# Neighbour sum of a graph network: three and four counted tiles of a group in turn, and four PSUM banks in the crossing ring

## The chip, the cores and the metric

The kernel runs on one core of a Trainium2 chip, in one launch. The metric is the device time of the whole kernel in microseconds (us): median 13698.49 of three runs (13697.69 to 13705.43).

## The reference

Four graph layers run one after the other on 12,500 nodes with 32 features and 212,500 edges that are sorted by their destination. The change lies in the third of them, which sums over each node's neighbours:

```python
msgs = x[edge_src]
summed = jax.ops.segment_sum(msgs, edge_dst, num_segments=n)
cnt = jax.ops.segment_sum(jnp.ones_like(edge_dst, dtype=x.dtype), edge_dst, num_segments=n)
neigh_mean = summed / jnp.maximum(cnt, 1.0)[:, None]
h = jnp.concatenate([x, neigh_mean], axis=1)
return jax.nn.relu(h @ W + b)
```

The stage under study computes `summed`; a row of ones beside it gives the count.

## The kernel before

`stage_neighbour_sum` is one stage of the program, with a barrier of all engines behind it. The edges lie in tiles of 128; eight tiles (J = 8) are a group, and there are NG = 208 groups, taken two at a time: 104 pairs, four groups (U = 4) in each of 52 trips of a loop. Since the edges are sorted by destination, all destinations of one tile lie in a window of WT = 16 nodes; a matrix `place` (edge by place in the window, 0 or 1) says where each edge goes. A second pass would take up edges outside that window; the trace shows one pass.

The eight tiles of a group are treated in two ways.

- Five are fetched (FETCHED = 5). GpSimd issues one indirect DMA for each tile (L465), which gathers the 128 source rows into `n_got`. TensorE multiplies them with `place` into a column block of `n_out` (L644).
- Three are counted (COUNTED = 3), with no gather at all. VectorE builds two matrices of zeros and ones by comparison: `n_owner` (L572, edge by row of the source) and `n_hot` (L574, edge by 100 blocks times 16 places, fp16). TensorE multiplies them (L629) in four parts of 400 columns; such a part is called a chunk below, and a tile of this kind a slot. The result says how often each source node goes to each place. ScalarE copies it out of PSUM into `n_kept` as bf16 (L494). TensorE then multiplies the node features, split into three bf16 terms (96 columns of weights), with `n_kept`, in 100 accumulated matmuls per pair (L603, `fold`), whose moving side has SLOTS * WT = 6 * 16 = 96 columns. A small matmul against ones gives the counts (L640).

A pair has 6 slots and so CHUNKS = 24 chunks. TensorE's order of work is written out: at chunk i it waits for the slot's matrices (`selected`, only at the first of four) and for a free bank of the ring (`moved_out`, RING = 6 banks), multiplies the chunk, and then does four or five of the hundred folds of the pair before. After the last chunk it does, for the first and then the second group (`half` 0 and 1), the matmuls L640 and L644, and says so in `summed`.

VectorE takes each group in turn: it waits for `summed` of the same half of the pair before, builds `place` (L564), and then for each counted tile `n_owner`, `n_hot` and two or three additions of the finished `n_out` of an earlier pair into `agg` (L524). There is one `n_owner` and one `n_hot` for each r = 0, 1, 2, used by both groups of a pair. ScalarE writes the indices of the next pair (L473) when the pair before is summed, then empties the chunks. GpSimd waits for those indices and issues 10 gathers per pair.

Of the kernel before, what the change touches and what calls it, by code (L numbers as in the profile page):

```python
# [6 lines left out]
I32 = mybir.dt.int32  # L7
F16 = mybir.dt.float16
BF16 = mybir.dt.bfloat16
ALU = mybir.AluOpType  # L10
# [4 lines left out]
P = 128  # L15
J = 8
GROUP = P * J
U = 4
# [10 lines left out]
T = NG * J  # L29
# [369 lines left out]
def stage_neighbour_sum(nc, ctx, table, h, agg, iota_c, idx_all, rel_all, base_all, passes_all):  # L399
# [2 lines left out]

    m_ = Maker(nc, ctx)
    COUNTED, FETCHED = 3, J - 3
    TERMS = 3 * C
    PARTS = 4
    PA = NB // PARTS
    RING = 6  # L410
    SLOTS = 2 * COUNTED
    CHUNKS = SLOTS * PARTS
    PAIRS = NG // 2
    ROUND = 1.5 * 2 ** 23
    idx = [m_.sb(f"n_idx{b}", [P, FETCHED], I32) for b in range(U)]
    got = [m_.sb(f"n_got{b}", [P, FETCHED, P]) for b in range(U)]
    place = [m_.sb(f"n_place{b}", [P, J, WT]) for b in range(2)]
    hot = [m_.sb(f"n_hot{r}", [P, NB * WT], F16) for r in range(COUNTED)]
    owner = [m_.sb(f"n_owner{r}", [P, P], F16) for r in range(COUNTED)]
    kept = [m_.sb(f"n_kept{b}", [NP, NB, SLOTS * WT], BF16) for b in range(2)]  # L420
    terms = m_.sb("n_terms", [NP, NB, TERMS], BF16)
    places = m_.sb("n_places", [P, NB, WT], F16)
    rows = m_.sb("n_rows", [P, P], F16)
    steps16 = m_.sb("n_steps16", [P, NB])
    key = m_.sb("n_key", [P, NG, COUNTED])
    level = m_.sb("n_level", [P, NG, COUNTED])
    part = m_.sb("n_part", [P, NG, COUNTED])
    sel = m_.sb("n_sel", [P, NG, COUNTED])
# [16 lines left out]
    def column(slot):  # L445
        return slot * WT

    def fetched_column(half, j):
        return (SLOTS + half * FETCHED + j) * WT

    with nc.Block() as block:
        @block.gpsimd
        def _(pool):
            for b in range(U):
                pool.memset(got[b][:, :, C:TERMS], 0.0).then_inc(cleared, 1)
                pool.memset(got[b][:, :, TERMS:P], 1.0).then_inc(cleared, 1)
            pool.memset(ones[:, :], 1.0).then_inc(cleared, 1)
            pool.memset(kept[1][:, :, :], 0.0).then_inc(cleared, 1)
            with pool.Fori(0, passes_of(pool)) as p:
                with pool.Fori(0, TRIPS) as it:  # L460
                    for b in range(U):
                        pool.wait_ge(indexed, (p * TRIPS + it) * U + b + 1)
                        pool.sem_inc(started, 1)
                        for j in range(FETCHED):
                            pool.indirect_dma_start(  # L465
                                out=got[b][:, j, 0:C], out_offset=None, in_=table[:, :],
                                in_offset=bass.IndirectOffsetOnAxis(ap=idx[b][:, j:j + 1], axis=0))\
                                .then_inc(gathered[b], 16)

        @block.scalar  # L470
        def _(act):
            def index(slot, group):
                act.activation(idx[slot][:, :], idx_all[:, bass.ds(group * J, FETCHED)], ACT.Copy).then_inc(indexed, 1)  # L473

            for b in range(2):
                act.activation(idx[b][:, :], idx_all[:, J * b:J * b + FETCHED], ACT.Copy).then_inc(indexed, 1)
            act.activation(terms[:, :, 0:C], h[:, :, :], ACT.Copy).then_inc(split, 1)
            act.wait_ge(blank, 1)
            act.activation(agg[:, NB * C:AGG], zero[:, 0:1].broadcast_to([P, AGG - NB * C]), ACT.Copy).then_inc(blank, 1)
            for n in range(1, 3):  # L480
                act.wait_ge(left, n)
                act.activation(terms[:, :, C * n:C * n + C], rest, ACT.Copy).then_inc(split, 1)
            with act.Fori(0, passes_of(act)) as p:
                with act.Fori(0, TRIPS) as it:
                    for q2 in range(2):
                        pair = act.snap((p * TRIPS + it) * 2 + q2)
                        act.wait_ge(summed, pair * 2 + 2)
                        for half in range(2):
                            index((2 * q2 + 2 + half) % U, it * U + 2 * q2 + 2 + half)
                        act.wait_ge(folded, pair + p + 1)  # L490
                        for i in range(CHUNKS):
                            slot, k = divmod(i, PARTS)
                            act.wait_ge(crossed, pair * CHUNKS + i + 1 + CHUNKS // 2)
                            act.activation(kept[q2][:, PA * k:PA * k + PA, column(slot):column(slot) + WT],  # L494
                                           crossing[i % RING][0:NP, 0:PA * WT].rearrange("p (a n) -> p a n", n=WT),
                                           ACT.Copy).then_inc(moved_out, 1)

        @block.vector
        def _(dve):
            chain = Chain(dve, setup)  # L500
            counted = lambda all_: all_[:, 0:T].rearrange("p (g j) -> p g j", j=J)[:, :, FETCHED:J]

            def whole(x):

# [13 lines left out]

            def add(b, half, t, count, start):

                col = fetched_column(half, t) if t < FETCHED else column(half * COUNTED + t - FETCHED)
# [31 lines left out]
            with dve.Fori(0, passes_of(dve)) as p:  # L553
                with dve.Fori(0, TRIPS) as it:
                    for q2 in range(2):
                        pair = dve.snap((p * TRIPS + it) * 2 + q2)
                        before = dve.snap((pair + 2 * p) * (2 * J) + J)
                        for half in range(2):
                            b = 2 * q2 + half
                            group = dve.snap(it * U + b)  # L560
                            m = dve.snap(pair * 2 + half + 1)
                            start = starts(group)
                            dve.wait_ge(summed, m)
                            dve.tensor_tensor(place[half][:, :, :], bc(nodes_row[:, :], [P, J, WT], 1),  # L564
                                              bc(rel_all[:, bass.ds(group * J, J)], [P, J, WT], 2), ALU.is_equal)\
                               .then_inc(placed, 1)
                            if half == 0:
                                dve.wait_ge(folded, pair + p + 1)
                            for r in range(COUNTED):
                                tile = bass.ds(group, 1)  # L570
                                dve.wait_ge(crossed, (m - 1) * (COUNTED * PARTS) + PARTS * (r + 1))
                                dve.tensor_scalar(owner[r][:, :], rows[:, :], sel[:, tile, r], None, ALU.is_equal)\  # L572
                                   .then_inc(selected, 1)
                                dve.tensor_scalar(hot[r][:, :], places[:, :, :].rearrange("p a n -> p (a n)"),  # L574
                                                  key[:, tile, r], None, ALU.is_equal).then_inc(selected, 1)
                                for t in range(J * r // COUNTED, J * (r + 1) // COUNTED):
                                    add(q2, half, t, before + (half * J + t), start[t])
                for n in range(2):
                    for half in range(2):
                        last = dve.snap((p * (PAIRS + 2) + PAIRS + n) * (2 * J) + J)  # L580
# [18 lines left out]
        def _(pe):  # L599
# [13 lines left out]
            pe.wait_ge(ready, 1)  # L613
            pe.sem_inc(summed, 2)
            pe.sem_inc(moved_out, RING)
            pe.sem_inc(crossed, CHUNKS // 2)
            with pe.Fori(0, passes_of(pe)) as p:
                with pe.Fori(0, TRIPS) as it:
                    for q2 in range(2):
# [14 lines left out]
                        for half in range(2):  # L634
                            b = 2 * q2 + half
                            pe.wait_ge(placed, pair * 2 + half + 1)
                            pe.wait_ge(gathered[b], use * (16 * FETCHED))
                            for r in range(COUNTED):
                                col = column(half * COUNTED + r)
                                pe.matmul(out[q2][TERMS:P, col:col + WT], ones[:, :], place[half][:, FETCHED + r, :],  # L640
                                          start=True, stop=True)
# [1562 lines left out]
```

## Time and profile before

| | us |
|---|---|
| median of the runs | 13698.49 |
| the profiled execution, its own time | 13698.05 |
| its span, first to last instruction | 13695.9 |
| TensorE (PE) busy in the span | 10672.5 (78%) |
| ScalarE (ACT) busy | 9914.0 (72%) |
| GpSimd (POOL) busy | 9523.5 (70%) |
| VectorE (DVE) busy | 7445.4 (54%) |

The neighbour sum begins at about 5607 us of the span and ends at about 7020 us. The shares of the table are means over all stages. PE's busy time is modelled from overlapping matmuls, so the distances from start to start say more than the durations. The granted clock of TensorE has two levels, 1.2 and 2.4 GHz; 1.00 in a view means the upper.

### The profile page before, as it was taken

How to read it: one execution, taken by the hardware profiler on the slowest of the kernel's cores; microseconds unless marked ns; L12 is line 12 of the kernel's file. 1: busy time of each engine (PE TensorE's matmuls, PEld its weight loads, DVE VectorE, ACT ScalarE, POOL GpSimd, SP SyncE). 2: the span in 40 equal slices, each digit the busy share in tenths (PEclk: the TensorE clock that was granted, in tenths of full speed). 3: DMA queues.
4: the chain of work that ended last, by engine and by line, in shares of the span. 5: the costliest groups of instructions: out<-in, count | busy, mean ns of one | idle time of the engine just before them, and what ended most of it. 6: DMA issues, size and time to landing. Idle time of an engine off the chain costs nothing. (4 is left out here: it accounts for less than half of the span.)

```text
span 13695.9 us, 312547 instructions
## 1 busy us (share of the span) xinstructions
PE 10672.5 (78%) x79641; PEld 6218.9 (45%) x79641; DVE 7445.4 (54%) x21679; ACT 9914.0 (72%) x37173; POOL 9523.5 (70%) x9002
## 2 busy tenths in 40 slices
PE   1888888799999999799976666667666667666666
PEld 1444444445555555588863333334333334333333
DVE  4888888866666666555543333334333334333333
ACT  3444444466666666577759888886888886988887
POOL 1666666567777777577747777775777775777775
PEclk5999999999999999799979999998999998999998
DMA  3333333233333333100001111111111111111110
GB/s 115 69 69 68 68 69 69 60 46 44 44 44 44 44 44 41 32 12 12 12 16 21 21 21 21 21 20 23 21 21 21 21 21 21 21 21 21 21 21 21
DMA packets 989769, 487.13 MB, mean 36 GB/s; under 512 B 662198, under 2 KB 928902, under 8 KB 987908
## 3 DMA queue, kind: packets, MB, share of 16 engines
q0 software_dynamic: 426368, 147.29, 9.5%
q1 hardware_dynamic: 502370, 209.22, 6.3%
q10 hardware_dynamic: 60960, 129.78, 3.4%
q8 instruction: 31, 0.51, 0.0%
q14 instruction: 40, 0.33, 0.0%
HBM read 412.95 MB, written 72.58 MB: 35 GB/s over the span
## 5 line engine op out<-in xcount | busy, mean ns | idle before, releaser
L724 POOL DMA_INDIRECT got_s<-table,idx_s x4992 | 4767.7, 955 | 1603.2 <-issue 1483.9
L768 ACT ACTIVATE xk_s<-got_s,bas_s 128x32 f32<-128x32 f32 x19968 | 4421.0, 309 | 370.6 <-DMA got_s<-table,idx_s 357.5
L880 PE MATMUL cross_s<-spot_s,xk_s 128*128 128x256 f32 x9984 | 3450.4, 438 | 1532.4 <-ACT xk_s L768 1320.0
L880 PEld LDWEIGHTS cross_s<-spot_s,xk_s 128*128 128x128 f32 x9984 | 1623.8, 201 | 3284.8 <-issue 1761.5
L783 DVE TENSOR_TENSOR agg<-agg,out_s 128x16 f32 x5040 | 819.9, 163 | 3773.6 <-PE out_s L838 3767.6
L1581 POOL DMA_INDIRECT sums_d<-sc_acc,sc_row x1248 | 2075.0, 1663 | 701.4 <-issue 359.3
L1725 PE MATMUL sc_bank<-sc_wide,sc_owner 128*128 128x512 f32 (+1 forms) x5880 | 2296.1, 548 | 46.2 <-DVEq L1657 42.6
L1027 POOL DMA_INDIRECT p_got<-table,p_idx x1672 | 1600.3, 957 | 804.0 <-issue 478.6
L817 DVE TENSOR_TENSOR spot_s<-bas_s,place_s 128x256 f32<-128x256 f32 x4992 | 2079.1, 417 | 2.6
L1605 ACT ACTIVATE sc_wide<-sc_hot,sc_msg 128x100 f32<-128x100 f32 x6656 | 1827.2, 456 | 0.0
L1725 PEld LDWEIGHTS sc_bank<-sc_wide,sc_owner 128*128 128x128 f32 x5880 | 1086.2, 190 | 1265.9 <-issue 1251.3
L736 ACT ACTIVATE kept_s<-cross_s 128x512 f32<-128x512 f32 x2496 | 1455.8, 583 | 271.4 <-PE cross_s L880 271.3
L1172 DVE TENSOR_TENSOR p_prod<-p_ys,p_hid 128x1024 f32<-128x1024 f32 x1248 | 1469.1, 1219 | 55.3 <-PE p_ys L1329 4.6
L465 POOL DMA_INDIRECT n_got<-table,n_idx x1040 | 1061.2, 1020 | 321.9 <-issue 313.0
L838 PE MATMUL out_s<-kept_s,wt_s 128*32 128x128 f32 x20160 | 809.3, 310 | 497.9 <-ACT kept_s L736 494.3
L494 ACT ACTIVATE n_kept<-n_crossing 125x400 bf16<-125x400 f32 x2496 | 1038.2, 562 | 52.6 <-PE n_crossing L629 19.6
L838 PEld LDWEIGHTS out_s<-kept_s,wt_s 128*32 128x32 f32 x20160 | 606.8, 122 | 764.8 <-issue 760.0
L629 PE MATMUL n_crossing<-n_hot,n_owner 128*128 128x400 f16 x2496 | 901.0, 361 | 51.5 <-DVE n_hot L574 50.2
L603 PE MATMUL n_out<-n_kept,n_terms 125*96 125x96 bf16 x10500 | 937.5, 217 | 0.0
L603 PEld LDWEIGHTS n_out<-n_kept,n_terms 125*96 125x96 bf16 x10500 | 860.8, 134 | 146.9
L1329 PE MATMUL p_ys<-p_stk,p_wy 32*128 32x256 f32 x9984 | 716.8, 401 | 268.3 <-DVE p_prod L1172 214.8
L1339 PE MATMUL p_sums<-p_prod,p_adder 128*32 128x512 f32 x5008 | 668.8, 606 | 95.6 <-DMA p_wy<-wy_laid_d 95.6
(297 smaller groups left out, 10483.0 us busy)
## 6 DMA issues: line engine op xcount, KB each, us to landing
p_hid<-hid_d ACTq DMA_DIRECT2D x209, 512.0 KB
sc_line<-srcf_d SPq DMA_DIRECT2D x209, 384.0 KB
got_s<-table,idx_s POOLq DMA_INDIRECT x4992
bas_s<-basis_d SPq DMA_DIRECT2D x624, 80.0 KB
p_win<-table SPq DMA_DIRECT2D x1680, 2.0 KB
p_got<-table,p_idx POOLq DMA_INDIRECT x1672
sc_win<-table SPq DMA_DIRECT2D x1664, 2.0 KB
sums_d<-sc_acc,sc_row POOLq DMA_INDIRECT x1248
```

The costliest lines, as they stand in the source:

```text
L603: ins = pe.matmul(out[b][0:TERMS, 0:SLOTS * WT], terms[:, a, :], kept[b][:, a, :], start=(a == 0), stop=(a == NB - 1))
L724: pool.indirect_dma_start(out=got[b][:, j, :], out_offset=None, in_=table[:, :], in_offset=bass.IndirectOffsetOnAxis(ap=idx[b][:, j:j + 1] ...
L736: act.activation(kept[s][:, :, 2 * r * WT:2 * (r + 1) * WT], cross[r][:, :, :, :].rearrange("p k t n -> p k (t n)"), ACT.Copy).then_inc(mo ...
L768: ins = act.activation(xk[s][:, j, k, :], got[b][:, j, :], ACT.Copy, scale=bas[b][:, j, k:k + 1])
L817: dve.tensor_tensor(spot[s][:, j, :, :], bc(bas[b][:, j, 4:20], [P, K12, WT], 2), bc(place[s][:, j, :], [P, K12, WT], 1), ALU.mult).then_i ...
L838: ins = pe.matmul(out[s][C * q:C * q + C, 0:J * WT], wt[:, 4 * i + q, :], kept[s][:, 4 * i + q, :], start=(i == 0), stop=(i == K12 // 4 - 1))
L880: ins = pe.matmul(cross[j // 2][:, :, j % 2, :], xk[s][:, j, :, :].rearrange("p k c -> p (k c)"), spot[s][:, j, :, :].rearrange("p k n -> ...
L1027: pool.indirect_dma_start(out=got[b][:, j, 0, :], out_offset=None, in_=table[:, :], in_offset=bass.IndirectOffsetOnAxis(ap=idx[b][:, j:j + ...
L1172: dve.tensor_tensor(prod[(b + r) % 2][:, 2 * k:2 * k + 2, :].rearrange("p q (s n) -> p q s n", s=2), ys[:, 2 * k:2 * k + 2, :].rearrange(" ...
L1581: pool.indirect_dma_start(out=sums_d[k][:, :], out_offset=bass.IndirectOffsetOnAxis(ap=row[b][:, j:j + 1], axis=0), in_=acc[b][:, j, :], i ...
L1605: ins = act.activation(wide[b % 2][i][:, :, c], hot[b % 2][i][:, :], ACT.Copy, scale=msg[b % 2][:, SENT + i, c:c + 1])
L1725: ins = pe.matmul(bank[n][:, 0:width], owner[slot][i][:, :], wide[s][i][:, :, :].rearrange("p b c -> p (b c)")[:, 512 * n:512 * n + width] ...
```

## The change

Of the two groups of a pair the first keeps three counted tiles and five fetched ones, the second gets four counted and four fetched. A pair then has 7 slots and 28 chunks in place of 6 and 24, 9 gathers in place of 10, and folds of 112 columns in place of 96. There is a fourth `n_owner` and `n_hot`. The arrays `key`, `level`, `part` and `sel` have four columns per group instead of three. The ring has four banks, so that 28 chunks are a whole number of rounds; 24 were with six. The waits are counted anew for slots that are no longer alike in both halves.

```diff
-    COUNTED, FETCHED = 3, J - 3
+    COUNTED = (3, 4)
+    FETCHED = tuple(J - c for c in COUNTED)
+    FEW = J - max(COUNTED)
...
-    RING = 6
-    SLOTS = 2 * COUNTED
+    RING = 4
+    SLOTS = sum(COUNTED)
     CHUNKS = SLOTS * PARTS
...
-    hot = [m_.sb(f"n_hot{r}", [P, NB * WT], F16) for r in range(COUNTED)]
-    owner = [m_.sb(f"n_owner{r}", [P, P], F16) for r in range(COUNTED)]
+    hot = [m_.sb(f"n_hot{r}", [P, NB * WT], F16) for r in range(J - FEW)]
+    owner = [m_.sb(f"n_owner{r}", [P, P], F16) for r in range(J - FEW)]
...
-    key = m_.sb("n_key", [P, NG, COUNTED])
+    key = m_.sb("n_key", [P, NG, J - FEW])
...
-                        for j in range(FETCHED):
+                        for j in range(FETCHED[b % 2]):
                             pool.indirect_dma_start(
...
-                            act.wait_ge(crossed, pair * CHUNKS + i + 1 + CHUNKS // 2)
+                            act.wait_ge(crossed, pair * CHUNKS + i + 1 + CHUNKS)
...
-                            for r in range(COUNTED):
+                            for r in range(COUNTED[half]):
                                 tile = bass.ds(group, 1)
-                                dve.wait_ge(crossed, (m - 1) * (COUNTED * PARTS) + PARTS * (r + 1))
-                                dve.tensor_scalar(owner[r][:, :], rows[:, :], sel[:, tile, r], None, ALU.is_equal)\
+                                t = FETCHED[half] + r - FEW
+                                used = PARTS * (slot_of(1 - half, r) + 1) + half * CHUNKS if r < COUNTED[1 - half] else CHUNKS
+                                dve.wait_ge(crossed, pair * CHUNKS + used)
+                                dve.tensor_scalar(owner[r][:, :], rows[:, :], sel[:, tile, t], None, ALU.is_equal)\
...
-                                for t in range(J * r // COUNTED, J * (r + 1) // COUNTED):
-                                    add(q2, half, t, before + (half * J + t), start[t])
+                                for n in range(J * r // COUNTED[half], J * (r + 1) // COUNTED[half]):
+                                    add(q2, half, n, before + (half * J + n), start[n])
...
-                            r = slot % COUNTED
+                            r = slot if slot < COUNTED[0] else slot - COUNTED[0]
...
-                            for r in range(COUNTED):
+                            for r in range(COUNTED[half]):
...
-                            for j in range(FETCHED):
+                            for j in range(FETCHED[half]):
```

## Rows read from the trace of the kernel before

**Rows 1.** Busy time by engine over the stage's loop, granted clock, DMA

```profile
core 0: us, PE busy (x) PEld busy (x) DVE busy (x) ACT busy (x) POOL busy (x), PEclk, DMA share, GB/s
5640.00:7000.00 1360.00, 1321.72 (x16142) 1155.71 (x16141) 781.05 (x3104) 1064.31 (x2691) 1043.35 (x1026) 0.92 0.07 12
```

**Rows 2.** Waits in the same stretch: total us, times, longest

```profile
POOL n_got L465 <- issue: 309.1, 1013, 0.6
PEld n_crossing L629 <- ACT n_kept L494: 37.8, 42, 1.0
PE n_crossing L629 <- DVE n_hot L574: 31.6, 40, 0.9
POOL n_got L465 <- ACT n_idx L473: 7.8, 13, 4.1
PE n_out L640 <- DMA n_got<-table,n_idx: 5.4, 12, 0.8
```

**Rows 3.** Groups by line, same stretch: busy us, mean ns, idle before

```profile
L465 POOL DMA_INDIRECT n_got<-table,n_idx x1026 | 1044.2, 1018 | 316.9 <-issue 309.1 <-ACT n_idx L473 7.8
```

**Rows 4.** Timeline of TensorE: first chunk of the first and last pair

```profile
5636.94 0.51 PE L629 MATMUL n_crossing<-n_hot,n_owner 128*128 128x400 f16 x1 [18.64 <-DVE n_hot L574]
...
6991.81 0.34 PE L629 MATMUL n_crossing<-n_hot,n_owner 128*128 128x400 f16 x1
```

**Rows 5.** Timeline of TensorE over one pair at the upper clock

```profile
6304.94 0.34 PE L629 MATMUL n_crossing<-n_hot,n_owner 128*128 128x400 f16 x1
6305.12 0.34 PE L603 MATMUL n_out<-n_kept,n_terms 125*96 125x96 bf16 x4
...
6308.85 0.33 PE L629 MATMUL n_crossing<-n_hot,n_owner 128*128 128x400 f16 x1
6309.03 0.39 PE L603 MATMUL n_out<-n_kept,n_terms 125*96 125x96 bf16 x5
6310.22 0.34 PE L629 MATMUL n_crossing<-n_hot,n_owner 128*128 128x400 f16 x1 [0.81 <-DVE n_hot L574]
...
6314.63 0.36 PE L640 MATMUL n_out<-n_place,n_ones 128*32 128x16 f32 x6
6314.92 1.29 PE L644 MATMUL n_out<-n_place,n_got 128*128 128x16 f32 x10
6316.14 0.36 PE L640 MATMUL n_out<-n_place,n_ones 128*32 128x16 f32 x6
...
6317.61 0.34 PE L629 MATMUL n_crossing<-n_hot,n_owner 128*128 128x400 f16 x1
```

**Rows 6.** Timeline of VectorE over the same pair

```profile
6309.06 0.29 DVE L564 TENSOR_TENSOR n_place<-n_nodes_row,rel_all 128x128 f32<-128x128 f32 x1 [0.78 <-issue]
...
6309.46 0.63 DVE L574 TENSOR_SCALAR n_hot<-n_places,n_key 128x1600 f16<-128x1600 f16 x1
...
6310.70 0.65 DVE L574 TENSOR_SCALAR n_hot<-n_places,n_key 128x1600 f16<-128x1600 f16 x1
...
6316.33 0.29 DVE L564 TENSOR_TENSOR n_place<-n_nodes_row,rel_all 128x128 f32<-128x128 f32 x1 [2.77 <-PE n_out L644]
...
6316.84 0.63 DVE L574 TENSOR_SCALAR n_hot<-n_places,n_key 128x1600 f16<-128x1600 f16 x1
```

**Rows 7.** Timeline of TensorE over a pair that opens at the lower clock

```profile
6343.52 0.34 PE L629 MATMUL n_crossing<-n_hot,n_owner 128*128 128x400 f16 x1
...
6345.13 0.53 PE L629 MATMUL n_crossing<-n_hot,n_owner 128*128 128x400 f16 x1
...
6345.78 0.53 PE L629 MATMUL n_crossing<-n_hot,n_owner 128*128 128x400 f16 x1
...
6356.78 0.34 PE L629 MATMUL n_crossing<-n_hot,n_owner 128*128 128x400 f16 x1
```

**Rows 8.** Timeline of ScalarE: the second half's copies of the pair in rows 5

```profile
6310.60 4.87 ACT L494 ACTIVATE n_kept<-n_crossing 125x400 bf16<-125x400 f32 x12 [0.25 <-PE n_crossing L629]
```

**Rows 9.** Timeline of VectorE at the stage's start

```profile
5614.01 3.97 DVE L533 CAST n_sel<-idx_all 128x624 f32<-128x624 int32 x1
...
5619.74 0.81 DVE L536 SCALAR_TENSOR_TENSOR n_key<-n_part,n_sel 128x624 f32<-128x624 f32 x1
```

**Rows 10.** Timeline of TensorE: the last flush of the stage

```profile
7005.03 6.17 PE L603 MATMUL n_out<-n_kept,n_terms 125*96 125x96 bf16 x100
```

More of the change, by code:

```diff
@@ L414, in stage_neighbour_sum @@
     ROUND = 1.5 * 2 ** 23
-    idx = [m_.sb(f"n_idx{b}", [P, FETCHED], I32) for b in range(U)]
-    got = [m_.sb(f"n_got{b}", [P, FETCHED, P]) for b in range(U)]
+    idx = [m_.sb(f"n_idx{b}", [P, FETCHED[b % 2]], I32) for b in range(U)]
+    got = [m_.sb(f"n_got{b}", [P, FETCHED[b % 2], P]) for b in range(U)]
     place = [m_.sb(f"n_place{b}", [P, J, WT]) for b in range(2)]
-    hot = [m_.sb(f"n_hot{r}", [P, NB * WT], F16) for r in range(COUNTED)]
-    owner = [m_.sb(f"n_owner{r}", [P, P], F16) for r in range(COUNTED)]
+    hot = [m_.sb(f"n_hot{r}", [P, NB * WT], F16) for r in range(J - FEW)]
+    owner = [m_.sb(f"n_owner{r}", [P, P], F16) for r in range(J - FEW)]
     kept = [m_.sb(f"n_kept{b}", [NP, NB, SLOTS * WT], BF16) for b in range(2)]
@@ L424, in stage_neighbour_sum @@
     steps16 = m_.sb("n_steps16", [P, NB])
-    key = m_.sb("n_key", [P, NG, COUNTED])
-    level = m_.sb("n_level", [P, NG, COUNTED])
-    part = m_.sb("n_part", [P, NG, COUNTED])
-    sel = m_.sb("n_sel", [P, NG, COUNTED])
+    key = m_.sb("n_key", [P, NG, J - FEW])
+    level = m_.sb("n_level", [P, NG, J - FEW])
+    part = m_.sb("n_part", [P, NG, J - FEW])
+    sel = m_.sb("n_sel", [P, NG, J - FEW])
     ones = m_.sb("n_ones", [P, C])
@@ L446, in column, with slot_of @@
         return slot * WT
+    def slot_of(half, r):
+        return half * COUNTED[0] + r
     def fetched_column(half, j):
-        return (SLOTS + half * FETCHED + j) * WT
+        return (SLOTS + half * FETCHED[0] + j) * WT
     with nc.Block() as block:
@@ L472, in index @@
             def index(slot, group):
-                act.activation(idx[slot][:, :], idx_all[:, bass.ds(group * J, FETCHED)], ACT.Copy).then_inc(indexed, 1)
+                act.activation(idx[slot][:, :], idx_all[:, bass.ds(group * J, FETCHED[slot % 2])], ACT.Copy).then_inc(indexed, 1)
             for b in range(2):
-                act.activation(idx[b][:, :], idx_all[:, J * b:J * b + FETCHED], ACT.Copy).then_inc(indexed, 1)
+                act.activation(idx[b][:, :], idx_all[:, J * b:J * b + FETCHED[b]], ACT.Copy).then_inc(indexed, 1)
             act.activation(terms[:, :, 0:C], h[:, :, :], ACT.Copy).then_inc(split, 1)
@@ L500, in _ @@
             chain = Chain(dve, setup)
-            counted = lambda all_: all_[:, 0:T].rearrange("p (g j) -> p g j", j=J)[:, :, FETCHED:J]
+            counted = lambda all_: all_[:, 0:T].rearrange("p (g j) -> p g j", j=J)[:, :, FEW:J]
             def whole(x):
@@ L519, in add @@
             def add(b, half, t, count, start):
-                col = fetched_column(half, t) if t < FETCHED else column(half * COUNTED + t - FETCHED)
+                col = fetched_column(half, t) if t < FETCHED[half] else column(slot_of(half, t - FETCHED[half]))
                 dve.wait_ge(added, count)
@@ L568, in _ @@
                                 dve.wait_ge(folded, pair + p + 1)
-                            for r in range(COUNTED):
+                            for r in range(COUNTED[half]):
                                 tile = bass.ds(group, 1)
-                                dve.wait_ge(crossed, (m - 1) * (COUNTED * PARTS) + PARTS * (r + 1))
-                                dve.tensor_scalar(owner[r][:, :], rows[:, :], sel[:, tile, r], None, ALU.is_equal)\
+                                t = FETCHED[half] + r - FEW
+                                used = PARTS * (slot_of(1 - half, r) + 1) + half * CHUNKS if r < COUNTED[1 - half] else CHUNKS
+                                dve.wait_ge(crossed, pair * CHUNKS + used)
+                                dve.tensor_scalar(owner[r][:, :], rows[:, :], sel[:, tile, t], None, ALU.is_equal)\
                                    .then_inc(selected, 1)
                                 dve.tensor_scalar(hot[r][:, :], places[:, :, :].rearrange("p a n -> p (a n)"),
-                                                  key[:, tile, r], None, ALU.is_equal).then_inc(selected, 1)
-                                for t in range(J * r // COUNTED, J * (r + 1) // COUNTED):
-                                    add(q2, half, t, before + (half * J + t), start[t])
+                                                  key[:, tile, t], None, ALU.is_equal).then_inc(selected, 1)
+                                for n in range(J * r // COUNTED[half], J * (r + 1) // COUNTED[half]):
+                                    add(q2, half, n, before + (half * J + n), start[n])
                 for n in range(2):
@@ L615, in _ @@
             pe.sem_inc(moved_out, RING)
-            pe.sem_inc(crossed, CHUNKS // 2)
+            pe.sem_inc(crossed, CHUNKS)
             with pe.Fori(0, passes_of(pe)) as p:
@@ L636, in _ @@
                             pe.wait_ge(placed, pair * 2 + half + 1)
-                            pe.wait_ge(gathered[b], use * (16 * FETCHED))
-                            for r in range(COUNTED):
-                                col = column(half * COUNTED + r)
-                                pe.matmul(out[q2][TERMS:P, col:col + WT], ones[:, :], place[half][:, FETCHED + r, :],
+                            pe.wait_ge(gathered[b], use * (16 * FETCHED[half]))
+                            for r in range(COUNTED[half]):
+                                col = column(slot_of(half, r))
+                                pe.matmul(out[q2][TERMS:P, col:col + WT], ones[:, :], place[half][:, FETCHED[half] + r, :],
                                           start=True, stop=True)
-                            for j in range(FETCHED):
+                            for j in range(FETCHED[half]):
                                 col = fetched_column(half, j)
```

## The prediction

> **What bounds the kernel now.** Only the neighbour sum changes, so I read that stage alone. The busy times over its loop come first: PE is busy 1321.72 of 1360 us, POOL 1043.35 [rows 1]. POOL looks idle for a fifth of the stretch, but the waits say otherwise: 309.1 us of it are "issue", about 0.3 us before each gather, and only 7.8 us are waits for indices [rows 2]. So a gather occupies POOL for (1044.2 + 309.1) / 1026 = 1.32 us [rows 3], ten take 13.2 us, and POOL never rests. PE hardly rests either: it waits 5.4 us for gathers in all, and 31.6 + 37.8 us inside the crossings, which are one gap told twice, for the weights and for the matmul [rows 2]. The loop's period is (6991.81 - 5636.94) / 103 = 13.154 us [rows 4]. Two engines are thus tied at this period, and to relieve one of them is worth only what the other lets through. The change takes one gather of ten off POOL and hands the tile to PE, VectorE and ScalarE. What PE's period is made of decides.
>
> A pair at the upper clock takes 6317.61 - 6304.94 = 12.67 us [rows 5]. Its first twelve chunks start from 6304.94 to 6308.85: 0.355 us each. The thirteenth could start 0.40 us after that, but starts at 6310.22: a gap of 0.97 us in which PE waits for `n_hot` of the second group. VectorE's chain explains it: it is let go when the first group of the pair before is summed (at 6316.33 for the next pair; by the same distance, 1.28 us ahead of PE's first chunk, at 6303.66 for this one), and reaches that `n_hot` at 6309.46 + 0.63 = 6310.09 [rows 6], 6.43 us later. So at the upper clock the cycle is: VectorE 6.43 us, 0.13 us to PE, twelve chunks up to 6314.63 (4.41 us), L640 and L644 of the first group (to 6316.14 and 0.19 us to VectorE: 1.70 us). The sum is 12.67 us. The second group's L640 and L644, 1.51 us, lie beside VectorE's 1.28 us.
>
> A pair that opens at the lower clock takes 6356.78 - 6343.52 = 13.26 us; its slow chunks stand 6345.78 - 6345.13 = 0.65 us apart [rows 7], about five of them, which costs 1.5 us, of which the gap swallows 1.0. The mean clock of 0.92 [rows 1] means that 16% of 1360 us, or 218 us, ran at half speed: at five chunks or 3.3 us a pair, some 60 to 65 of the 103 pairs. Mixed, PE alone would need about 13.0 us. The rest up to 13.15 comes where POOL is late.
>
> **The change part by part.** Prices per pair.
>
> *POOL.* One gather less: 9 x 1.32 = 11.9 us in place of 13.2. POOL now waits for indices, which ScalarE writes when the pair before is summed, a whole pair ahead of their use; 11.9 us fit. By itself this is worth at most 13.15 - 13.0 = 0.1 us, and nothing once PE's period is longer.
>
> *Folds.* 100 of them, 112 columns in place of 96. Four print 0.34 us and five 0.39 us [rows 5], so one adds 0.04 to 0.05 us. Its moving side is 96 columns, 40 ns at 2.4 GHz; I take 0.043 us, that it goes by columns, and that 16 more add 6.7 ns: +0.67 us. Bounds: 0, if something other than columns sets the distance, and 1.3 us if all ran at 1.2 GHz. I take 0.67.
>
> *Chunks.* A chunk without its folds is 0.355 - 4.17 x 0.043 = 0.176 us. Four more: +0.70 us (0.6 to 1.3, the latter all at the lower clock). They belong to the second group, behind the gap. A chunk now carries 100 / 28 = 3.57 folds of 0.050: 0.176 + 0.18 = 0.356 us, so the pace hardly changes and there are 28 chunks.
>
> *L640 and L644.* The second group trades a gathered tile for a counted one: the six L640 records of a group take 0.29 us, 0.10 per tile, the ten L644 records 6316.14 - 6314.92 = 1.22 us, 0.24 per tile [rows 5]: -0.15 us. In a fast pair PE then only waits that much longer for `n_hot`; there it is worth nothing.
>
> *VectorE.* The first group's work is the same instruction by instruction, so the 6.43 us stay. The second group has four tiles with two additions each, 6310.70 - 6309.46 = 1.24 us apart [rows 6], against 4 x 0.356 = 1.42 us for which PE works on a slot: VectorE stays ahead, and ends some 9.4 us into the pair, before its next start at 12.8. The new waits on `crossed` name slots that PE has long passed. Cost 0; were a VectorE tile to take over 1.42 us, the difference would come four times.
>
> *The ring of four banks.* ScalarE copies a chunk every (4.87 - 0.50) / 11 = 0.397 us, a single copy taken as 0.50 us [rows 8], slower than PE's 0.356. Chunk k of a half is copied from 0.38 + 0.397 k, its bank is free some 0.6 us later, and PE wants it at 0.356 (k + 4) = 1.42 + 0.356 k. That is late from k = 11 on, so only at the end of a half's sixteen chunks, by 0.1 us at most. With six banks it never was. In a pair that opens slowly there is no gap in which ScalarE can catch up; after the slow chunks 23 follow, and ScalarE holds PE back for the last seven or so, 7 x 0.04 = 0.3 us. Bounds: 0, and all chunks at ScalarE's pace, which is the second rival.
>
> At this place the Trainium skill bears on the change: its page Perfetto Trace Analysis, section Matmul Optimizations, says to see that all 8 PSUM banks are in use. The change goes from eight to six. By that rule the second rival below would be the likely case; by the rows the ring costs the 0.1 to 0.3 us above.
>
> *The sum for a pair.* Upper clock: the sixteen chunks take 16 x 0.356 = 5.70 us, and the 4.41 us held 0.15 beyond 12 x 0.355: 6.43 + 0.13 + 5.85 + 1.70 = 14.11 us, with the ring's share 14.1 to 14.2; I take 14.1. Lower clock at the start: 13.26 + 0.67 + 0.70 - 0.15 + 0.3 = 14.8, and with the slow folds' extra columns 14.9 us. How many pairs open slowly depends on where the low phases fall, and a period that moves from 13.2 to over 14 will meet them otherwise. The rows show 0.6 of the pairs; all between none and all is possible. The slow chunks follow the L640 and L644 stretch, in which PE does little, and a longer period has that stretch less often: I take 0.4. Mean 14.1 + 0.4 x 0.8 = 14.42 us. Against 13.154 that is +1.27 us, times 104 pairs = +132 us.
>
> *The stage's ends.* The arrays of 624 become 832 elements: the cast (3.97 us) gives +1.3, some nine steps of at most 0.81 us each [rows 9] about +2, less 0.8 where VectorE waited for ScalarE. The last flush of 100 folds, 6.17 us [rows 10], gets +1, the update at the end of the pass +0.7. Together +4 us (2 to 6).
>
> The total against the profiled execution's 13698.05 us (span 13695.9 and 2.15 around it): 13698.05 + 132 + 4 = 13834 us. The runs' median, 13698.49, is 0.4 us away, which I ignore.
>
> **The rivals.**
>
> *A, gathers were the bound and the new work is hidden: not slower.* For it: POOL is filled to the last 7.8 us. Place: the 0.97 us gap of PE and the waits for gathers. If folds cost nothing by columns and the four chunks (0.70 us) went into the gap, PE would stay at its own 13.0 us, or 12.9 with the 0.15: 104 x (13.0 - 13.154) + 4 = -12 us, 13686 us. It decides if PE's extra work per pair is below 0.15 us. Against it: the added chunks are behind the gap, and without any gap PE still has 12.67 - 0.97 + 1.37 - 0.15 = 12.9 us of work per fast pair, so that even the perfect case gains only 25 us (0.18%).
>
> *B, the ring makes ScalarE's copies the pace.* If the way from a chunk to its free bank is longer than I read, all chunks go at 0.397 us. Fast pair: 14.1 + 16 x 0.041 = 14.7; slow pair: 14.9 + 0.7 = 15.6. Mixed 15.1: +202 + 4, 13904 us. For it: two banks fewer, ScalarE slower than PE. Against: four banks give 1.42 us of way and I count about 1.0.
>
> *C, the clock.* The same mechanism as my forecast, but no pair opens slowly: 14.1, +98 + 4, 13800 us. All of them do: 14.9, +182 + 4, 13884 us.
>
> **How the numbers follow.** My forecast with C as its two ends: 0.87 (the middle 0.6, each end somewhat over 0.1). B 0.08. A 0.04. Something else 0.01. Likeliest 13834 us. The range from 13790 to 13890 holds C's ends and leaves out B and A. A difference under 0.2% (27 us) can't be told from none in this kernel. Faster by more than that is out of reach of even A's perfect case, I leave 0.02; within it: A, 0.04; slower 0.94.
>
> **What would show it.** In the profile after, the loop's period should be 14.1 to 14.9 us. A fast pair should still have a gap of about 1 us behind chunk 12, ended by `n_hot`, and sixteen chunks at 0.36 us behind it. Five and four folds side by side should show 0.05 us a fold. POOL should wait for `n_idx` some 2 us per pair. Waits of PE for `n_kept` in the last chunks of a slow pair should appear where there were none. All other stages should keep their times within a few us. I am wrong if the folds of 112 columns are no slower than those of 96, if PE waits for a bank from the fifth chunk on, or if the period stays below 13.5 us.

## The result and the profile after

The changed kernel takes 13829.83 us (13828.41 to 13835.91, four runs) against 13701.96 us (13697.69 to 13706.39) of the kernel before: 1.0094 times the time, 95% interval 1.0077 to 1.0112. It is slower by 128 us; 13834 us were forecast. The runs of either kernel lie within 9 us of each other, so the difference is clear, though it is under 1%. The profiled execution has a span of 13828.7 us.

The loop of the neighbour sum, from its start to its end, by the same view as [rows 1]: busy us and instructions of each engine, granted clock.

```profile
core 0: us, PE busy (x) PEld busy (x) DVE busy (x) ACT busy (x) POOL busy (x), PEclk, DMA share, GB/s
5645.00:7110.00 1465.00, 1398.97 (x16360) 1209.58 (x16358) 844.57 (x3273) 1204.60 (x3070) 888.38 (x918) 0.95 0.06 10
```

The waits in that stretch (total us, times, longest), to be held against [rows 2]:

```profile
POOL n_got L471 <- ACT n_idx L479: 328.1, 102, 6.7
POOL n_got L471 <- issue: 248.8, 816, 0.3
...
PEld n_crossing L637 <- ACT n_kept L500: 66.9, 62, 1.1
PE n_crossing L637 <- ACT n_kept L500: 58.8, 62, 1.0
```

GpSimd, which waited 7.8 us for indices in all, now waits 328.1 us, 3.2 us in each pair. Its relief is complete, and the loop is no shorter for it. PE's waits inside the crossings are the gap of the fast pairs, 62 times about 1 us; there were 42.

The first chunk of the first and of the last pair, as in [rows 4]:

```profile
5639.45 0.51 PE L637 MATMUL n_crossing<-n_hot,n_owner 128*128 128x400 f16 x1 [19.20 <-DVE n_hot L582]
...
7115.84 0.34 PE L637 MATMUL n_crossing<-n_hot,n_owner 128*128 128x400 f16 x1
```

The period is (7115.84 - 5639.45) / 103 = 14.334 us in place of 13.154, and 103 x 1.18 = 121.5 us of the loss lie there. One pair at the upper clock on TensorE, as in [rows 5] (start us, us, what, how many in a row, idle before and its releaser):

```profile
6141.87 0.34 PE L637 MATMUL n_crossing<-n_hot,n_owner 128*128 128x400 f16 x1
6142.05 0.31 PE L611 MATMUL n_out<-n_kept,n_terms 125*96 125x112 bf16 x3
6142.20 0.33 PE L637 MATMUL n_crossing<-n_hot,n_owner 128*128 128x400 f16 x1
6142.37 0.36 PE L611 MATMUL n_out<-n_kept,n_terms 125*96 125x112 bf16 x4
...
6145.72 0.33 PE L637 MATMUL n_crossing<-n_hot,n_owner 128*128 128x400 f16 x1
6145.89 0.31 PE L611 MATMUL n_out<-n_kept,n_terms 125*96 125x112 bf16 x3
6147.15 0.34 PE L637 MATMUL n_crossing<-n_hot,n_owner 128*128 128x400 f16 x1 [0.95 <-ACT n_kept L500]
...
6152.92 0.36 PE L648 MATMUL n_out<-n_place,n_ones 128*32 128x16 f32 x6
6153.21 1.29 PE L652 MATMUL n_out<-n_place,n_got 128*128 128x16 f32 x10
6154.43 0.43 PE L648 MATMUL n_out<-n_place,n_ones 128*32 128x16 f32 x8
...
6155.92 0.34 PE L637 MATMUL n_crossing<-n_hot,n_owner 128*128 128x400 f16 x1
```

And VectorE from its start on this pair to its start on the next, as in [rows 6]:

```profile
6140.57 0.29 DVE L570 TENSOR_TENSOR n_place<-n_nodes_row,rel_all 128x128 f32<-128x128 f32 x1 [4.24 <-PE n_out L652]
...
6145.98 0.29 DVE L570 TENSOR_TENSOR n_place<-n_nodes_row,rel_all 128x128 f32<-128x128 f32 x1 [0.77 <-issue]
...
6146.38 0.65 DVE L582 TENSOR_SCALAR n_hot<-n_places,n_key 128x1600 f16<-128x1600 f16 x1
...
6154.63 0.29 DVE L570 TENSOR_TENSOR n_place<-n_nodes_row,rel_all 128x128 f32<-128x128 f32 x1 [3.48 <-PE n_out L652]
```

The pair takes 6155.92 - 6141.87 = 14.05 us. Twelve chunks come 0.350 us apart, the thirteenth 1.43 us after the twelfth. The profile names ScalarE as the releaser of that gap, but VectorE's `n_hot` ends at 6146.38 + 0.65 = 6147.03, 0.12 us before PE goes on, just as before the change. Two runs below settle it: with six banks (e4) the gap stays, and with VectorE's additions moved out of the first group (e7) it is gone. The sixteen chunks of the second group take 5.77 us. The cycle is VectorE 6147.03 - 6140.57 = 6.46 us, 0.12 us to PE, the chunks' 5.77 us, and 6154.63 - 6152.92 = 1.71 us for the first group's sums: 14.06 us, the pair's 14.05 but for rounding.

The pair ahead of the one shown, from 6127.06 to 6141.87, opens at the lower clock and takes 14.81 us:

```profile
6127.64 0.54 PE L637 MATMUL n_crossing<-n_hot,n_owner 128*128 128x400 f16 x1
6127.98 0.58 PE L611 MATMUL n_out<-n_kept,n_terms 125*96 125x112 bf16 x4
6128.35 0.54 PE L637 MATMUL n_crossing<-n_hot,n_owner 128*128 128x400 f16 x1
...
6138.00 0.34 PE L637 MATMUL n_crossing<-n_hot,n_owner 128*128 128x400 f16 x1
...
6138.39 0.34 PE L637 MATMUL n_crossing<-n_hot,n_owner 128*128 128x400 f16 x1
```

At its start a chunk with four folds takes 0.71 us, its last chunks come 0.40 us apart. By the distances between chunks (three or more of them over 0.55 us at a pair's start), 41 of 103 pairs open slowly; 61 did before.

At the two ends: the cast of the setup takes 5.25 us where it took 3.97 [rows 9], the last flush 6.71 us where it took 6.17 [rows 10].

```profile
5614.77 5.25 DVE L539 CAST n_sel<-idx_all 128x832 f32<-128x832 int32 x1
```
```profile
7130.36 6.71 PE L611 MATMUL n_out<-n_kept,n_terms 125*96 125x112 bf16 x100
```

### The profile page after: what moved, and what is told of

Its sections match the earlier page's. It is cut to its first block and busy times, and to the rows that moved or that the text cites. A ratio compares the mean times of both kernels' runs of the same rounds, so it can differ in the third digit from the quotient of the medians.

```text
span 13828.7 us, 315147 instructions
## 1 busy us (share of the span) xinstructions
PE 10760.0 (78%) x80057; PEld 6282.0 (45%) x80057; DVE 7521.9 (54%) x21887; ACT 10069.2 (73%) x37589; POOL 9383.6 (68%) x8898
## 5 line engine op out<-in xcount | busy, mean ns | idle before, releaser
L471 POOL DMA_INDIRECT n_got<-table,n_idx x936 | 910.1, 972 | 584.4 <-ACT n_idx L479 330.6
L500 ACT ACTIVATE n_kept<-n_crossing 125x400 bf16<-125x400 f32 x2912 | 1192.9, 577 | 59.6 <-PE n_crossing L637 51.2
L637 PE MATMUL n_crossing<-n_hot,n_owner 128*128 128x400 f16 x2912 | 1010.2, 351 | 85.3 <-ACT n_kept L500 58.8
L611 PE MATMUL n_out<-n_kept,n_terms 125*96 125x112 bf16 x10500 | 1037.7, 218 | 0.0
L611 PEld LDWEIGHTS n_out<-n_kept,n_terms 125*96 125x96 bf16 x10500 | 950.5, 129 | 156.2
```

Of the source, the lines that this page charges most:

```text
L611: ins = pe.matmul(out[b][0:TERMS, 0:SLOTS * WT], terms[:, a, :], kept[b][:, a, :], start=(a == 0), stop=(a == NB - 1))
```

## The experiments

All times are medians, with the ratio to the kernel before and its 95% interval; the kernel before took 13698.7 to 13699.3 us beside them. For the loop's length I use one view: the instructions that build `n_place`, one per group, whose first and last starts are 103 pairs and one half apart. For the kernel before, the changed one and the runs that carry most:

```profile
L564 DVE TENSOR_TENSOR n_place<-n_nodes_row,rel_all x208: 291/292/294, 5635.6 to 6996.1; 128x128 f32<-128x128 f32 x104
```
```profile
L570 DVE TENSOR_TENSOR n_place<-n_nodes_row,rel_all x208: 291/292/294, 5638.1 to 7119.9; 128x128 f32<-128x128 f32 x104
```

| run | gathers, slots in two pairs | time, us | loop, us | against before | pairs that open slowly | clock in the loop |
|---|---|---|---|---|---|---|
| before | 20, 12 | 13699 | 1360.5 | | 61 of 103 | 0.92 |
| changed | 18, 14 | 13829.8 | 1481.8 | +121.3 | 41 | 0.95 |
| e1 | 18, 12 | 13689.9 | 1349.4 | -11.1 | 67 | 0.91 |
| e2 | 20, 12, folds of 112 | 13754.4 | 1412.9 | +52.4 | 64 | 0.91 |
| e3 | 20, 12, four banks | 13700.4 | 1359.3 | -1.2 | 62 | 0.92 |
| e4 | 18, 14, six banks | 13799.9 | 1463.6 | +103.1 | 31 | 0.96 |
| e5 | 18, 14, four first | 13759.0 | 1414.6 | +54.1 | 12 | 0.99 |
| e6 | 22, 10 | 13799.7 | 1454.2 | +93.7 | 85 | 0.86 |
| e7 | 20, 12, no gap | 13695.2 | 1345.3 | -15.2 | 73 | 0.89 |
| e8 | 19, 13, no gap | 13750.5 | 1410.0 | +49.5 | 103 | 0.88 |
| e9 | 19, 13, early sums | 13647.7 | 1303.0 | -57.5 | 1 | 1.00 |
| e10 | 18, 14, early sums | 13686.4 | 1345.7 | -14.8 | 1 | 1.00 |
| e11 | 20, 12, early sums | 13685.4 | 1343.8 | -16.7 | 22 | 0.96 |

The loop's length, the slow pairs and the clock come from one profiled execution of each. The forecast's theory is that PE's own period sets the pace, tied with GpSimd's gathers before the change and alone after it. The rivals are that the gathers were the bound (A) and that the ring costs most of the loss (B).

**e1: one gather less, and nothing else.**

```diff
-                        for j in range(FETCHED):
+                        for j in range(FETCHED - b % 2):
...
-                            pe.wait_ge(gathered[b], use * (16 * FETCHED))
+                            pe.wait_ge(gathered[b], use * (16 * (FETCHED - half)))
```

> The kernel before with 9 gathers per pair in place of 10 and nothing else (the fifth tile of each second group isn't gathered; its rows count as zero, so its neighbours are left out of the sum). My theory: PE's own period of about 13.0 us stays, POOL falls to 11.9 us per pair and waits for n_idx about 1 us per pair; the loop's period goes from 13.15 to 13.0 us, -10 to -20 us, 13685 us. Rival A (gathers are the bound): the period falls by up to 1.2 us, -120 us, 13580 us.

Measured: 13689.92 us, 0.9992 (0.9983 to 1.0001); the loop is 11.1 us shorter. GpSimd's waits in this run:

```profile
POOL n_got L467 <- issue: 249.2, 818, 0.3
...
POOL n_got L467 <- ACT n_idx L475: 181.6, 102, 5.2
```

It waits 1.8 us a pair. A tenth of GpSimd's gathers was taken away and 11 of a possible 135 us of the loop came back; by the medians of the whole kernel it is 9 us, and the interval just reaches no change. Rival A is out.

**e2: folds of 112 columns, and nothing else.**

```diff
-    kept = [m_.sb(f"n_kept{b}", [NP, NB, SLOTS * WT], BF16) for b in range(2)]
+    kept = [m_.sb(f"n_kept{b}", [NP, NB, SLOTS * WT + WT], BF16) for b in range(2)]
...
-                    ins = pe.matmul(out[b][0:TERMS, 0:SLOTS * WT], terms[:, a, :], kept[b][:, a, :],
+                    ins = pe.matmul(out[b][0:TERMS, 0:SLOTS * WT + WT], terms[:, a, :], kept[b][:, a, :],
```

> The kernel before with folds of 112 columns (16 columns of zeros more), all else as before. My theory: a fold takes 0.050 in place of 0.043 us. In a pair at the upper clock half of it falls into the gap: 12.67 + 0.33 = 13.0 us; in a pair that opens slowly 13.26 + 0.7 = 14.0 us. With half of the pairs slow 13.5 us, +0.35 x 104 = +36 us, 13737 us (+15 to +60, by the share). If columns don't set the fold's time: no change, 13700 us.

Measured: 13754.44 us, 1.0041 (1.0027 to 1.0054). First and twelfth chunk of a fast pair:

```profile
6108.40 0.34 PE L630 MATMUL n_crossing<-n_hot,n_owner 128*128 128x400 f16 x1
...
6112.53 0.33 PE L630 MATMUL n_crossing<-n_hot,n_owner 128*128 128x400 f16 x1
```

They lie 4.13 us apart, 0.375 us a chunk against 0.355 [rows 5]. With 4.17 folds a chunk that is 5 ns a fold, not the 6.7 ns of the columns, 0.5 us a pair and not 0.67. The fast pair is 13.05 us long as forecast. The slow ones took 13.8 us and there were 64, not half of 103, with some of 14.9 us among them, in which the slow stretch was twice as long. So the loss is near the upper end of what was expected: the folds alone cost +52 us in the loop, though a fast pair grew by only 0.38 us.

**e3 and e4: the ring by itself, in both kernels.** One line each: `RING = 4` in the kernel before, `RING = 6` in the changed one.

> The kernel before with a ring of four banks. My theory: nothing in a pair at the upper clock; in a slow pair about the last seven chunks stand 0.397 in place of 0.355 us apart, +0.3 us, so 13.5 us; mean +0.05 to +0.15 us, +5 to +15 us, 13711 us. Rival B (the ring is what costs): all chunks at 0.397 us, +0.5 us a pair or more, +55 us, 13755 us.

> The changed kernel with a ring of six banks; each pair begins again at bank 0, which is free because PE waits for all copies of the pair before at its start. My theory: the last chunks of a slow pair go back from 0.40 to 0.36 us, 14.77 to 14.5 us, a fast pair from 14.04 to 14.0 us; at 0.4 slow pairs the period falls from 14.33 to 14.2 us, -14 us, 13816 us. Rival B: the loss of 128 us is mostly the ring's and goes back by 60 us or more, below 13770 us.

Measured: e3 13700.39 us, 1.0001 (0.9992 to 1.0010), no change; its slow pairs take 13.3 us and not the expected 13.5. e4 13799.85 us, 1.0075 (1.0061 to 1.0088), 30 us below the changed kernel, 18 of them in the loop. In e4 a fast pair takes 14.00 us and a slow one 14.50, as forecast (14.04 and 14.8 with four banks). The twelfth and the thirteenth chunk of a fast pair of e4:

```profile
6380.14 0.33 PE L637 MATMUL n_crossing<-n_hot,n_owner 128*128 128x400 f16 x1
...
6381.57 0.34 PE L637 MATMUL n_crossing<-n_hot,n_owner 128*128 128x400 f16 x1 [0.95 <-ACT n_kept L500]
```

They are still 1.43 us apart, so the ring and its copies don't make the gap. Ten fewer pairs open slowly, which was not forecast. The ring costs 0.05 us in a fast pair and 0.3 in a slow one with seven slots, and next to nothing with six. Rival B in its full form is out.

**e5: four counted tiles in the first group, three in the second.** `COUNTED = (4, 3)`.

> The changed kernel with the four counted tiles in the first group of a pair and three in the second. The work of every engine is the same; only the order moves. My theory (in a pair at the upper clock the cycle runs through VectorE's first group, the second group's chunks and the first group's sums): VectorE's part grows by one tile's two matrices, 6.43 to about 7.15 us, the second group has 12 chunks in place of 16, 1.4 us less, and the first group's sums have one gathered tile less, 0.15 us: 14.04 to about 13.25 us. A pair that opens slowly has no gap to lose and stays at 14.75 to 14.8 us. With half of them slow the period is 14.0 us: -30 us, 13800 us (-15 to -60, by the share). If only the sum of PE's work counts, nothing changes: 13830 us.

Measured: 13759.01 us, 1.0041 (1.0027 to 1.0055): the same work in another order is 71 us faster than the changed kernel. The direction holds, and the gap behind the first group is gone, as the cycle through VectorE wants it and the sum of PE's work alone doesn't; the size doesn't hold. Fast pairs take 13.35 to 13.65 us, not 13.25: 17 of the 27 distances between chunks in one of them are 0.40 us, ScalarE's pace (0.397 by [rows 8]), which it never makes up without the gap. And only 12 pairs open slowly, though the sums lie back to back as in the changed kernel. Why so few is open.

**e6: the same form the other way round, three and two.** `COUNTED = (3, 2)`.

> The change's form turned the other way: three and two counted tiles, 11 gathers, 20 chunks, folds of 80 columns, four banks. My theory (tie of PE and POOL): now POOL is the bound, 11 x 1.32 = 14.5 us a pair; +1.3 us x 103 = +130 us, 13830 us, and PE waits for n_got about 2 us a pair. If PE alone set the pace, the period would fall to about 12.3 us, -90 us, 13610 us.

Measured: 13799.69 us, 1.0074 (1.0060 to 1.0087). PE now waits for gathers:

```profile
PE n_out L648 <- DMA n_got<-table,n_idx: 112.4, 77, 3.0
```

That is from 5645 to 6990 us, some 1.1 us a pair, where 2 were forecast. The period is 14.07 us, that is 1.28 us a gather, not 1.32; the loss is 94 us in the loop in place of 130. With 18, 20 and 22 gathers in two pairs the kernel takes 13830, 13699 and 13800 us: the tie that the forecast read from two engines without waits.

**e7 and e8: PE's period shortened.** Both have six banks, four of the pair's additions in the first group and twelve in the second, and the ones of a group in one matmul. e7 has three counted tiles everywhere, e8 a fourth in every fourth group.

```diff
+    COUNTED = (3, 3, 3, 4)
...
+    SHARES = (((0, 1), (1, 2), (2, 4)), ((4, 6), (6, 8), (8, 16)), ...
...
-                            for r in range(COUNTED[half]):
-                                col = column(slot_of(half, r))
-                                pe.matmul(out[q2][TERMS:P, col:col + WT], ones[:, :], place[half][:, FETCHED[half] + r, :],
-                                          start=True, stop=True)
+                            col = column(slot_of(q2, half, 0))
+                            pe.matmul(out[q2][TERMS:P, col:col + COUNTED[b] * WT], ones[:, :],
+                                      place[half][:, FETCHED[b]:J, :].rearrange("p j n -> p (j n)"), start=True, stop=True)
```

> Three counted tiles in all groups as before, six banks, but with PE's period shortened: VectorE does 4 of the pair's 16 additions in the first group and 12 in the second, so that the second group's n_hot comes about 1 us earlier, and the three L640 matmuls of a group are one of 48 columns (-0.2 us a group). My theory: PE alone would need 11.7 us in a fast and 12.9 us in a slow pair; POOL's ten gathers hold the period at 13.05 to 13.1 us: -5 to -10 us, 13692 us. If PE's own period were what the time follows, it would fall by 0.7 us a pair, -70 us, 13630 us.

> As the run before it, with a fourth counted tile in the second group of every other pair: 13 slots and 19 gathers in two pairs. POOL then needs 9.5 x 1.32 = 12.5 us per pair. PE by my rates: 12.1 us in a fast pair, 13.6 in a slow one. With half of them slow 12.85 us: -0.3 x 104 = -30 us, 13670 us, faster than both kernels. If what PE gains is given back in its waits for n_hot or for banks: 13.1 us, 13695 us.

Measured: e7 13695.17 us, 0.9997 (0.9988 to 1.0006). The twelfth and the thirteenth chunk of a fast pair:

```profile
6160.35 0.34 PE L654 MATMUL n_crossing<-n_hot,n_owner 128*128 128x400 f16 x1
...
6160.75 0.34 PE L654 MATMUL n_crossing<-n_hot,n_owner 128*128 128x400 f16 x1
```

The gap is gone and fast pairs of 11.77 us appear, yet the loop still averages 13.04 us a pair, as forecast. GpSimd's ten gathers hold it; but as 73 pairs open slowly and take 13.2 us, PE is nearly full here as well, and e11 below separates the two. e8 13750.49 us, 1.0040 (1.0026 to 1.0053): 80 us slower than forecast. Its loop:

```profile
5645.00:7040.00 1395.00, 1383.60 (x15234) 1187.90 (x15233) 791.68 (x3170) 1142.98 (x2864) 985.11 (x970) 0.88 0.09 11
```

The clock is the lowest but one, 0.88, and every one of the 103 pairs opens slowly: they take 13.5 and 13.8 us in turn, to within 0.02 us over most of the loop. Here is the end of one such pair and the beginning of the next:

```profile
6058.26 0.27 PE L664 MATMUL n_out<-n_place,n_ones 128*32 128x48 f32 x2
6058.46 1.29 PE L668 MATMUL n_out<-n_place,n_got 128*128 128x16 f32 x10
6059.68 0.27 PE L664 MATMUL n_out<-n_place,n_ones 128*32 128x48 f32 x2
6059.89 1.40 PE L668 MATMUL n_out<-n_place,n_got 128*128 128x16 f32 x10
6061.15 0.51 PE L654 MATMUL n_crossing<-n_hot,n_owner 128*128 128x400 f16 x1
```

The two groups' sums lie back to back, 2.9 us of small matmuls, and the chunk behind them runs at 0.51 in place of 0.34 us. The granted clock falls at nearly the same place of all 103 pairs, 0.2 to 0.4 us ahead of the first chunk. The time that PE's fast path gained was given to the clock.

**e9 to e11: the sums of the first group before the last slot.** PE does the first group's sums four chunks before the end of the crossings, and the second group's after it. Additions are eight and eight again; the rest is as in e7 and e8.

```diff
                             slot, k = divmod(i, PARTS)
+                            if i == CHUNKS[q2] - PARTS:
+                                sums(0)
...
                         ins.then_inc(folded, 1)
+                        sums(1)
```

> 19 gathers and 13 slots in two pairs, six banks, one L640 matmul per group, as the mixed kernel before it; the additions again eight and eight. New: PE does the first group's sums (ones and gathered tiles) before the last slot's four chunks, and the second group's after them. That parts the 3.4 us in which PE does little into two of about 1.5 us, and lets VectorE start the next pair 1.4 us earlier, so that the gap before the second group goes. My theory: the slow openings come from that low stretch; without it hardly any pair opens slowly, PE needs 12.2 us a pair and POOL 9.5 x 1.31 = 12.4 us: period 12.5 us, -65 us, 13635 us, faster than both kernels. If the slow clock comes whatever the order: 13.6 us, 13750 us.

> The same order of the sums with the change's counted tiles (three and four in every pair, 18 gathers in two pairs), six banks. My theory: PE alone sets the period, 13.0 us of work at the upper clock with no gap; with few slow pairs 13.1 us, -5 us, 13693 us, 135 us faster than the changed kernel. If 0.4 of the pairs still open slowly (1.5 us each, no gap to swallow it): 13.7 us, 13755 us.

> The same order of the sums with three counted tiles in every group (20 gathers in two pairs). My theory: POOL's gathers are the bound, 13.05 us a pair; PE would need 11.5 us and waits for n_got over 1 us a pair: -10 us, 13690 us. If the order of PE's work, not the gathers, had held the kernel: 11.7 us, 13560 us.

Measured: e9 13647.68 us, 0.9964 (0.9950 to 0.9977), faster than both kernels: 52 us under the one before, 182 under the changed one. e10 13686.42 us, 0.9990 (0.9981 to 0.9999). e11 13685.39 us, 0.9992 (0.9983 to 1.0001). The loop and the end of a pair in e9:

```profile
5645.00:6960.00 1315.00, 1267.19 (x15560) 1092.33 (x15558) 831.31 (x3233) 1122.54 (x2904) 974.92 (x973) 1.00 0.08 12
```
```profile
6393.37 0.24 PE L654 MATMUL n_out<-n_place,n_ones 128*32 128x48 f32 x2
6393.55 1.29 PE L658 MATMUL n_out<-n_place,n_got 128*128 128x16 f32 x10
6394.69 0.33 PE L670 MATMUL n_crossing<-n_hot,n_owner 128*128 128x400 f16 x1
...
6396.13 0.30 PE L654 MATMUL n_out<-n_place,n_ones 128*32 128x64 f32 x2
6396.36 1.06 PE L658 MATMUL n_out<-n_place,n_got 128*128 128x16 f32 x8
6397.28 0.33 PE L670 MATMUL n_crossing<-n_hot,n_owner 128*128 128x400 f16 x1
```

The clock in e9 stays at 1.00, the chunk behind each sum takes 0.33 us, and two pairs take 25.19 us, 12.6 each, against 12.5 forecast. e8 and e9 differ in two things, the order of the sums and the spread of the additions. e4 and e10 tell the two apart: both have the change's own split of tiles, six banks and the same spread of the additions, and differ in the order of the sums. Two small things go with it: the ones of a group as one matmul, which e7 and e8 have too, with 73 and 103 slow pairs, and VectorE's wait for the folds of the pair before (`folded`), which stands behind its first two comparisons in e9 to e11; the latter wasn't tried alone. The slow pairs go from 31 to 1, the clock from 0.96 to 1.00 and the time from 13799.85 to 13686.42 us; about 1 us a pair of that is the shorter fast pair, 13.0 in place of 14.0 us.

The order alone doesn't keep the clock up. In e11 the first group's sums come early too, but 22 pairs open slowly, and there PE waits for gathers ahead of the sums:

```profile
5896.45 0.24 PE L654 MATMUL n_out<-n_place,n_ones 128*32 128x48 f32 x2 [2.00 <-DMA n_got<-table,n_idx]
5896.62 2.31 PE L658 MATMUL n_out<-n_place,n_got 128*128 128x16 f32 x10
5898.78 0.49 PE L670 MATMUL n_crossing<-n_hot,n_owner 128*128 128x400 f16 x1
```

Behind the first pair, each of e11's slow openings follows 2.8 to 5.05 us between the last chunk of a pair and the first of the next; in e9 and e10 that stretch is 1.6 to 1.9 us. Some pairs of e11 open fast behind 2.8 to 3.4 us as well, so the stretch alone doesn't decide either. And e11 shows what the gathers are worth: against e7 it has 22 slow pairs in place of 73, and its period is still 13.01 us, ten gathers of 1.30 us.

## Why the prediction was right

Point by point, forecast first:

- *Which engines bound.* PE and POOL tied. e1, e6 and e7 show both sides of it: a gather fewer gives 11 us, one more costs 94, and a PE that is free to go faster gives at most 17 (e7, e11). e6 also has fewer chunks and four banks, so its 94 us are the price of the exchange and not of the gather alone.
- *POOL's relief is worth up to 0.1 us a pair.* e1: 11.1 / 103 = 0.11 us.
- *Folds +0.67 us.* Mis-sized: 0.5 us, 5 ns a fold in place of 6.7.
- *Chunks 0.356 us apart, four more, +0.70 us.* 0.350 us apart. No run has the four chunks alone: 121 us of the loop less 52 for the folds (e2) and 18 for the ring (e4), plus the 11 that the gather gives back (e1), leave 62 us, 0.6 us a pair, if the parts add up. The second group's part took 5.77 us, forecast 5.85.
- *L640 and L644.* The second group's ones are eight records in 0.35 us instead of six in 0.29, its gathered tiles eight records instead of ten. From the last chunk to the next pair's first it is 3.47 us, in fast and slow pairs and in both kernels, so PE reached the next pair no earlier. The forecast took 0.15 us off a slow pair for this, which didn't come.
- *VectorE's 6.43 us stay, the gap stays.* 6.46 us, and 14.05 us for a fast pair, forecast 14.1; the gap is 1.43 us from chunk to chunk, 1.37 before.
- *Four banks: 0.1 us in a fast pair, 0.3 in a slow one.* By e4 0.05 and 0.3. In a slow pair the last seven or eight chunks stand 0.40 us apart, as worked out. In the loop the two banks are worth 18 us, where e4's expectation said 14; ten pairs fewer opened slowly as well. The medians differ by 30 us; the other 12 lie outside the loop and in the differences between the runs of one kernel.
- *A slow pair 14.9 us.* 14.75 to 14.81.
- *0.4 of the pairs slow.* 41 of 103. That this hit was luck: the reason given, that a longer period has the low stretch less often, doesn't hold, since e2 and e8 have longer periods than the kernel before and 64 and 103 slow pairs against 61. Over all runs the count goes from 1 to 103 of 103, and no rule found here orders it. Had all pairs of the changed kernel opened slowly, as in e8, the time would have been about 14.8 us a pair and 13875 us, still inside the range. The range was built for that.
- *The sum.* A period of 14.42 us was forecast and 14.33 measured, 9 us too much over the loop: the folds, the pace of the chunks and the 0.15 us at the end of a slow pair were each off by a tenth or two, most of them to the high side. That 13834 lies within 5 us of the median is in part luck: some 6 us of the measured difference lie outside the stage (next point), where none were forecast.
- *The ends +4 us.* First chunk 2.5 us later, of which 0.8 lie ahead of the stage; the flush +0.5, where +1 was forecast. The step behind the stage that uses the nodes' counts starts 126.2 us later than before, where 136 were forecast; the remaining 6.6 us of the span's 132.8 lie in stages that the change doesn't touch, and the runs of one kernel differ by as much.

On the banks, the page Perfetto Trace Analysis of the Trainium skill, section Matmul Optimizations, asks for all 8. The runs agree in sign and limit the size: six banks of ring in place of four, with the two of `n_out` all eight, are worth 30 us by the medians in the changed kernel (e4), 18 of them in the loop, and nothing in the kernel before (e3).

## What to carry to other kernels

An engine that never waits is not yet the bound: where two engines are both full, add up the cycle of each, and see which one the change leaves longer. Look for the order of work before its amount: the same split of tiles took 13830 and 13759 us in two orders with four banks, and 13800 and 13686 us in two orders with six. And where a loop has a stretch of small matmuls, try to part it with dense work, and see that no wait takes its place; the clock that it costs can be more than the step that one is weighing.

## What the runs showed of the hardware

The granted clock of the same stage ran from 0.86 to 1.00 with the order and the amount of the work. With the two sums back to back, some 3 us of matmuls of few columns, chunks ran 0.65 to 0.71 us apart in place of 0.35 to 0.37 for about five chunks in many pairs, in e8 in all. With the sums apart, 1.2 to 1.4 us each, and no wait for gathers at them, one pair of 103 did (e9, e10: clock 1.00); with the sums apart and waits of up to 2.2 us for gathers it was 22 (e11: 0.96).

How many pairs open slowly is not explained. The loop's mean period alone doesn't decide it: 13.65, 13.67 and 13.68 us went with 103, 64 and 12 slow pairs (e8, e2, e5), and all three have their sums back to back. Such a loop's time doesn't follow its work smoothly.

At the upper clock a chunk with four folds took 0.351 us with 96 columns and 0.370 us with 112 (before, e2): 5 ns a fold, where the forecast had 6.7 for 16 columns at 2.4 GHz. At the lower clock the same two took 0.653 and 0.707 us: 13.5 ns a fold, and 16 columns at 1.2 GHz are 13.3. So the price by columns held at the lower clock, and at the upper it was some 30% less; why is open.
